# Splitting seven of eight numerators, measuring three of four token tiles on VectorE and weaving ScalarE's pairs, in a recurrence and quantised feed-forward kernel

### What does this kernel compute?

```python
# x, ctx: (8, 512, 1024) f32
def step(carry, kv_t):                      # wkv: scan over 512 tokens, per channel
    aa, bb, pp = carry
    kt, vt = kv_t
    ww = u + kt
    q = jnp.maximum(pp, ww)
    e1, e2 = jnp.exp(pp - q), jnp.exp(ww - q)
    y_t = (e1 * aa + e2 * vt) / (e1 * bb + e2)
    ...
x = x + tanh(g_xattn) * wkv(time_decay, time_first, layernorm(x), ctx)
x = x + tanh(g_ffn) * ffn(layernorm(x))     # int8-quantised 1024 -> 4096 -> gelu -> 1024
```

### What was edited?

`BY_POOL` names seven chunks in place of four: all but chunk 4. The VectorE copies at the start of a split chunk become one, and both scans come after the wait for the scaling. VectorE measures tiles 0 to 2 and ScalarE tile 3. ScalarE issues another operation between the logarithm and the exponential of each reciprocal. TensorE makes the y product of chunk s - 2, not s - 1, behind the transposes of chunk s + 1.

```diff
-        DVE_TILES, ACT_TILES = range(2), range(2, NT)
+        DVE_TILES, ACT_TILES = range(3), range(3, NT)
-        BY_POOL = (0, 2, 5, 7)
+        BY_POOL = (0, 1, 2, 3, 5, 6, 7)
...
# ScalarE
-                own = Chain(act, act_own)
+                own = Lagged(act, act_own)
...
-                        k = stat.slot()
+                        stat.sync()
+                        k = stat.n % 2
...
-                def reciprocal(n, s):
+                def reciprocal(n, s, between):
+
                     den = nd_at(s)[:, 1, :]
                     act.wait_ge(nd_ready, n + 1)
-                    own(nc.scalar.activation(den, den, ACT.Ln, scale=lsc[:, s:s + 1]))
+                    own.count(nc.scalar.activation(den, den, ACT.Ln, scale=lsc[:, s:s + 1]))
+                    between()
+                    own.sync()
                     nc.scalar.activation(den, den, ACT.Exp, scale=-1.0, bias=lbi[:, s:s + 1]).then_inc(recip, 1)
...
+                def within(b, par, s, first, last):
+
+                    def other():
+                        if s == 0:
+                            exp_k(b, par, 1, (2,))
+                        elif s == 1 and not last:
+                            x_squares(b + 1, 1 - par, ACT_TILES)
+                        elif s == 2 and not last:
+                            x_rsqrt(b + 1, 1 - par)
+                        elif s == 3 and not first:
+                            x2_mean(b - 1)
+                        elif s in (4, 5) and not last:
+                            exp_k(b + 1, 1 - par, 0, (2 * s - 8,))
+                        elif s == 6 and not first:
+                            x2_square(b - 1, 2)
+                        elif s == 7 and not last:
+                            exp_k(b + 1, 1 - par, 1, (0,))
+
+                    return other
...
# VectorE
                     if s in BY_POOL:
-                        nc.vector.tensor_copy(state[:, 1, 0:1], kv[:, 1, 0:1])
+                        dve.wait_ge(num_act, split_before(b, s) + 1)
+                        nc.vector.tensor_copy(state[:, :, 0:1], kv[:, :, 0:1]).then_inc(scans, 1)
                         scan_one(state, kv, s, 1)
-                        dve.wait_ge(num_act, split_before(b, s) + 1)
-                        nc.vector.tensor_copy(state[:, 0, 0:1], kv[:, 0, 0:1]).then_inc(scans, 1)
                         scan_one(state, kv, s, 0)
...
-                        if s in DVE_TILES and not last:
-                            last_bn = x_bn(b + 1, gen_next, 1 - par, s)
-                            if s == DVE_TILES[-1]:
+                        if s < 2 and not last:
+                            for t in DVE_TILES[s:s + 1 + s]:
+                                last_bn = x_bn(b + 1, gen_next, 1 - par, t)
+                            if s:
                                 x_moments(last_bn, 1 - par, DVE_TILES)
...
# TensorE
-                        if s:
-                            y_product(b, NC * b + s - 1, s - 1)
+                        if s > 1:
+                            y_product(b, NC * b + s - 2, s - 2)
                         elif not first:
-                            y_product(b - 1, NC * b - 1, NC - 1)
+                            y_product(b - 1, NC * b + s - 2, NC + s - 2)
...
+                y_product(LAST, NC * NB - 2, NC - 2)
                 pe.wait_ge(nd_ready, NC * NB - 1)
```

More of the change, by code:

```diff
@@ L851, in batch @@
                         else:
-                            reciprocal(NC * b + s, s)
+                            reciprocal(NC * b + s, s, within(b, par, s, first, last))
                         if s == 0:
[L854 to L869, removed]
+                            exp_k(b, par, 1, (3,))
+                        if s == 0 and not last:
+                            x_sums(b + 1, gen_next, 1 - par, ACT_TILES)
+                        if s in (4, 5) and not last:
+                            exp_k(b + 1, 1 - par, 0, (2 * s - 7,))
+                        if s == 7 and not last:
+                            exp_k(b + 1, 1 - par, 1, (1,))
                         if s == 3 and not last:
@@ L873, in batch @@
                             for t in X2_SQUARE.get(s, ()):
-                                x2_square(b - 1, t)
+                                if (s, t) != (6, 2):
+                                    x2_square(b - 1, t)
                         if s == 1 and not first:
```

### What did one profiled run look like?

The page is one execution under the profiler, slowest core; times in us unless marked ns, Lnnn a source line. Parts: engine busy times, 40 slices in busy tenths (PEclk is TensorE's granted clock), DMA queues, the critical chain, the costliest instruction groups (busy, mean ns, idle before and its releaser), DMA issues.

```text
span 1173.0 us, 18384 instructions
## 1 busy us (share of the span) xinstructions
PE 1072.1 (91%) x5388; PEld 586.3 (50%) x5431; DVE 908.2 (77%) x1208; ACT 643.7 (55%) x984; POOL 446.4 (38%) x404
## 2 busy tenths in 40 slices
PE   3767777777899999999999999998999999999998
PEld 3666666666555444444444444433444444444443
DVE  6999999999987656564645555798887887878883
ACT  5899999996886333333333333354544454354530
POOL 2777788777212322332323234502211221113211
PEclk9989898888999999999999999999999999999999
DMA  7334453531168999988898979986677777677652
GB/s 287 144 149 161 193 207 151 215 143 72 72 172 234 303 300 316 290 266 279 244 288 245 294 241 290 260 305 247 243 250 263 284 258 248 246 270 288 239 192 107
DMA packets 196386, 271.53 MB, mean 231 GB/s; under 512 B 83024, under 2 KB 148608, under 8 KB 194560
## 3 DMA queue, kind: packets, MB, share of 16 engines
q1 hardware_dynamic: 196352, 271.12, 70.0%
HBM read 151.54 MB, written 100.66 MB: 215 GB/s over the span
## 4 chain that ended last, share of the span: by engine, by line
PE 65%; DVE 5%; issue 4%; ACT 3%; DMA 3%; POOL 1%; SPq 0%; ACTq 0%; POOLq 0%; DVEq 0%
PE psum L1713 29%; PE psum L1744 26%; PE psum L1757 4%; PE psum L1657 4%; DMA arena<-arena 2%; DVE arena L1055 1%; PE psum L1568 1%; DMA arena<-h_spill 1%; ACT arena L1003 1%; PE psum L1664 1%; ACT arena L794 1%; DVE arena L1077 0%; DVE mx L1146 0%; ACT arena L789 0%; DVE am L1136 0%
## 5 line engine op out<-in xcount | busy, mean ns | idle before, releaser
L1713 PE MATMUL psum<-arena 128*128 128x512 bf16 x1741 | 381.6, 379 | 1.8
L1744 PE MATMUL psum<-arena 128*128 128x512 f16 x1520 | 331.2, 379 | 3.7 <-ACT arena L1020 2.1
L1713 PEld LDWEIGHTS psum<-arena 128*128 128x128 bf16 x1776 | 173.8, 98 | 209.3
L982 ACT ACTIVATE arena<-psum,cols,sc 128x1024 f32<-128x1024 f32 x111 | 133.6, 1204 | 251.3 <-PE psum L1713 242.0
L1744 PEld LDWEIGHTS psum<-arena 128*128 128x128 f16 x1520 | 148.5, 98 | 183.8 <-ACT arena L1020 3.0
L1351 DVE TENSOR_REDUCE hmax<-arena 128x1024 f32 (+1 forms) x111 | 134.4, 1218 | 132.6 <-ACT arena L982 132.1
L1003 ACT ACTIVATE arena<-arena,one 128x1024 f32<-128x1024 f32 x125 | 152.4, 1237 | 84.9 <-DMA arena<-h_spill 81.7
L738 POOL TENSOR_TENSOR arena<-arena 128x1024 f32<-128x1024 f32 x32 | 86.7, 2720 | 286.8 <-DMA arena<-x_spill 279.4
L1055 DVE TENSOR_TENSOR_SCAN arena<-dec,psum 128x511 f32<-128x511 f32 x126 | 148.2, 1204 | 0.0
L1433 DVE TENSOR_SCALAR arena<-arena 128x1024 f16<-128x1024 f32 x128 | 113.2, 889 | 40.4 <-ACT arena L1003 40.4
L1595 PE MATMUL psum<-tgi,arena 128*128 128x128 f32 x504 | 75.0, 295 | 55.6 <-POOL arena L635 55.5
(11 more groups left out here) (164 smaller groups left out, 1265.5 us busy)
## 6 DMA issues: line engine op xcount, KB each, us to landing
arena<-h_spill SPq DMA_DIRECT2D x128, 512.0 KB, 4.5
h_spill<-arena SPq DMA_DIRECT2D x112, 512.0 KB, 4.4
arena<-in_L_ffn_w_dram SPq DMA_DIRECT2D x36, 512.0 KB, 4.8
arena<-in_ctx_dram SPq DMA_DIRECT2D x16, 1024.0 KB, 11.7
x_spill<-arena SPq DMA_DIRECT2D x8, 2048.0 KB, 6.6
arena<-x_spill SPq DMA_DIRECT2D x32, 512.0 KB, 5.4
out_dram<-arena SPq DMA_DIRECT2D x30, 512.0 KB, 2.7
arena<-in_x_dram SPq DMA_DIRECT2D x7, 2048.0 KB, 8.0
```

The source lines that it names most:

```text
L982: nc.scalar.activation(HST[slot].rearrange("p (a s) -> p a s", a=2), psum[:, 2 * (slot % 2):2 * (slot % 2) + 2, :], ACT.Gelu, scale=sc1[:, ...
L1713: last = nc.tensor.matmul(bank(2 * (slot % 2) + h), W1S[jj][:, c, :], xqT(2 * tg_ + h)[:, c, :], start=(c == 0), stop=(c == NC - 1))
L1744: last = nc.tensor.matmul(bank(k), lhs[:, i, :], rhs[:, i, :], start=(i == 0 and not onto), stop=(i == KH - 1), skip_group_check=onto)
```

### How fast was the old version?

| what | value |
|---|---|
| time, median (range) | 1175.91 us (1175.35 to 1176.8) |
| profiled execution: its time / its span | 1174.94 / 1173.0 us |
| granted TensorE clock, mean | 0.973 |
| busy over the span: PE, DVE, ACT, POOL | 91%, 77%, 55%, 38% |
| 90 to 270 us, DVE: one half-tile of bn_stats; one maximum (L1146) | 682 ns x20; 1214 ns x20 |
| 90 to 270 us, ACT: one sum (L765), one square (L773) | 1041 ns x10, 1133 ns x10 |
| 90 to 270 us, ACT: logarithm (L823), exponential (L824) | 723 ns x42, 723 ns x41 |
| 90 to 270 us, POOL: one multiplication or addition of 128x512 | 1273 ns |

### What was expected?

VectorE and ScalarE were taken as full, at 35.1 us a batch. Six middle batches add 0 to 2 us, the first about 0, the last gains 1 to 2: near zero, 1175.5 us, range 1166 to 1183.

### Faster or slower?

Change in run time: +1.1%.

The changed kernel took 1189.17 us in the median (1188.18 to 1191.11), against 1175.91 us before: a ratio of 1.0111, 95% interval 1.0096 to 1.0126, so 13.3 us slower. The profiled execution took 1191.0 us, with a span of 1188.8 us.

A forecast was written before the change was run, and what follows sets the result against it.

The forecast's parts named there:

- VectorE nets 0.9 us less a batch, ScalarE 1.7 less, GpSimd goes from 26 to 30: Work per batch before the feed-forward part: VectorE -0.9 us, ScalarE about -1.7, GpSimd from 26 to 30 us of 35.
- Stalls in chunks 5 to 7, and a chain scan, addition, scaling, scan across the batch's end with 1.5 us of idle ScalarE: Split chunks start about 1.4 us later; next chunk 0's scaling awaits chunk 7's addition, some 1.5 us of idle ScalarE.
- Laid out, a middle batch comes to 35.1 to 35.4 us: Middle batches, savings and stalls together: 35.1 to 35.4 us against 35.1, so six add 0 to 2 us.
- The first batch is held by GpSimd, about 0: First of eight batches: GpSimd holds it, so its time changes by about 0.
- The last batch, without measuring, gains 1 to 2 us: Last of eight batches: it has no measuring and becomes 1 to 2 us shorter.
- Hiding 0.13 us behind each logarithm: ScalarE's reciprocals: another operation hides some 0.13 us behind each of eight logarithms a batch.
- The strongest way to slower, 36.3 us a batch and 1183 us: ScalarE's lag reaches VectorE in every split chunk: middle batch 36.3 us, kernel 1183; slower in any way had chance 0.34.

### Why was the prediction wrong?

The forecast was about no change, 1175.5 us; measured were 1189.17. The main cause, as far as the runs show it: the three added splits and the moved wait make VectorE wait 3.0 us a batch for ScalarE's scalings. Its whole idle time grows by 2.1 us a batch (1.2 to 3.3), where the forecast had entered about 1, and the change takes only 0.6 us of work a batch off it; together that is the batch of 36.3 us in place of 34.8. Two things bring the waits:

- **The larger: GpSimd's additions at the end of a batch.** GpSimd works 12.3 us without a gap there (11.2 before, with one addition fewer), and the scaling of the next batch's first chunk must now wait for the last addition, because seven splits share two buffers; ScalarE idles 1.9 us. With all seven additions cut to one column of 512 the kernel took 1177.15 us, within 0.2% of the kernel before, and a middle batch 34.8 us and not 36.3. That run also shortens the four additions that were there before, so it bounds the cost from above. With only the three new splits taken back the kernel took 1182.35 us and a batch 35.6.
- **The smaller: both scans of a split chunk now stand behind ScalarE's scaling.** With the wait put back between the scans the kernel took 1181.54 us and a batch 35.2; VectorE's waits for scalings fell from 3.0 to 0.5 us a batch. Put alone into the kernel before, the moved wait cost 0.27% (0.13 to 0.40).
- The two overlap within a batch. With the wait put back and the additions cut to one column together, the kernel took 1171.98 us against 1177.65 before and a batch 34.5: 1.8 us less than the change, against 1.1 and 1.5 for the edits alone. What either costs depends on whether the other is there: 0.7 to 1.5 us a batch for the additions, 0.3 to 1.1 for the wait.

Point by point:

- *VectorE nets 0.9 us less a batch, ScalarE 1.7 less, GpSimd goes from 26 to 30.* Right in kind: by busy time 0.6, 1.2 and from 27.1 to 30.3. The forecast's own terms give 0.8 (2.1 - 1.3) and about 1.5 (2.3 - 1.8 + 8 x 0.13).
- *Stalls in chunks 5 to 7, and a chain scan, addition, scaling, scan across the batch's end with 1.5 us of idle ScalarE.* Right in mechanism. The waits came before chunks 6, 7, 0 and 1 (1.29, 0.49, 0.79 and 0.42 us), and ScalarE idled 1.9 us.
- *Laid out, a middle batch comes to 35.1 to 35.4 us.* This step failed: it was 36.3, and the six middle batches lost 7.8 us, not 0 to 2. The mis-sized term is VectorE's waiting. With 0.9 us of work saved from 35.1, a batch of 35.1 to 35.4 leaves 0.9 to 1.2 us for the stalls and the chain together. Measured were 3.0 us of waits for scalings, of which 0.9 replaced idle time that VectorE had before. The waits before chunks 6 and 7 are 1.8 of them; they stayed as they were when the additions were cut short, so they come from ScalarE's own list. The other 1.2 are the end of the batch, where the forecast's chain has the addition follow the scan. In the trace chunk 7's scans ended at 161.2 us and its addition began at 162.8, 1.6 us later, behind two multiplications by v and a product in GpSimd's queue.
- *The first batch is held by GpSimd, about 0.* Wrong in size: chunk 0 of the second batch started 4.3 us later. The first scan now waits for a scaling and starts 1.8 us later, and the batch itself took 34.8 us and not 32.3. With the additions cut to one column it took 32.1, so GpSimd does hold it; but with four splits in place of seven it still took 34.3, so the added splits are not the reason, and which part of the change is stays open.
- *The last batch, without measuring, gains 1 to 2 us.* Wrong by its sign: it lost 1.1 up to the start of chunk 7. The saving came, and waits ate it: 1.6 us before chunk 1, and 2.5 us before the last scan, because chunk 6 is now split and its addition must leave the buffers that this scan uses as scratch. With four splits there was no such wait, and this stretch took 32.2 us against 33.4, the gain that was forecast.
- *Hiding 0.13 us behind each logarithm.* It shortened ScalarE's work by 0.9 us a batch and nothing else: with the woven operations moved back behind the exponentials a batch took the same 36.3 us.
- *The strongest way to slower, 36.3 us a batch and 1183 us.* That was the length of a batch that came, in part by luck: its reason, ScalarE late in every split chunk, holds for four of seven, and GpSimd's queue is not in it. The total was set too low because it took the first and last batches as no worse; they added 5.4 us.

Perfetto Trace Analysis, in the Trainium skill, says under "Identifying the Most-Contended Engine" to optimize the engine with the highest occupancy first. Here, in the batches of the first part, VectorE and ScalarE had the highest occupancy of the engines (96% and 98%), both got less work and the kernel slowed; the occupancies did not show why, the list of waits did. The same skill's GPSIMD Engine Reference, under "Engine selection", advises VectorE for elementwise additions, GpSimd being about twice as slow with two inputs. The traces agree in kind: moving a chunk's term off VectorE saves it 0.56 us (1284 to 727 ns) and costs GpSimd 1.27 us, besides 0.70 us of scaling on ScalarE.

What stays open: how much of the cost of GpSimd's additions comes through the shared buffer and how much through the late multiplications by v. At the end of a batch the transposes were done at 163.8 us and the buffer free at 164.1; no run has a third buffer. No run takes back the third measured tile or the later y product alone, so what these two give or cost is not shown. The 0.44% that the kernel gained with both costs out is not wholly the change's own saving, as its four old additions were cut short too.

### What carries over to other kernels?

Before moving work from a full engine to one that is 78% busy, lay the second engine's queue out in time: what counts is where in its queue the new work stands and who waits for it, not the engine's share. Here a stretch of 11.2 us without a gap had no scaling waiting for its last item; at 12.3 us one did, and VectorE behind it. A wait moved ahead of work that used to cover it costs up to the length of that work, so merging two tiny copies (0.06 us saved) can cost a microsecond. An odd number of items on two buffers makes the first of the next round wait for the last of this one; look at the wrap, and at whoever uses those buffers next.

### What did the runs show of the hardware?

Two dependent operations of ScalarE (the logarithm and the exponential of a reciprocal, in the kernel before) start 0.74 to 0.76 us apart and independent ones of the same length 0.62 us, so a dependence costs about 0.13 us there. This is all that weaving can save on each pair.
